# Another order of the same steps on all five engines of a decoder layer

**Profile.** How to read it: one execution, slowest core, us unless ns; L and a number is a source line. 1 busy time by engine, 2 the same in 40 slices (tenths; PEclk the granted TensorE clock), 3 DMA queues, 4 the chain that set the end, 5 groups by cost and what they waited for, 6 DMA issues and landing times.

```text
span 252.0 us, 3945 instructions; the slowest of 8 cores (247.4 to 252.0 us)
## 1 busy us (share of the span) xinstructions
PE 232.6 (92%) x1312; PEld 157.6 (63%) x1312; DVE 167.7 (67%) x560; ACT 119.4 (47%) x198; POOL 76.2 (30%) x76
## 2 busy tenths in 40 slices
PE   7678997998898798999999999999999999999992
PEld 7575683454657354666753445453588889998881
DVE  6599944686365989798399978747388661315045
ACT  2361414371271711185565658769966362532220
POOL 6004329568829450016960002521001010000003
PEclk9999997999999999999999999999999999999997
DMA  6863599559358395491079178251235533202004
GB/s 155 237 196 70 133 184 231 142 102 300 89 121 155 104 218 60 82 117 16 5 202 138 21 100 193 68 186 48 86 98 183 184 119 86 79 7 83 0 3 166
DMA packets 25956, 30.03 MB, mean 119 GB/s; under 512 B 3272, under 2 KB 15304, under 8 KB 25928
## 3 DMA queue, kind: packets, MB, share of 16 engines
q1 hardware_dynamic: 25936, 29.78, 49.6%
HBM read 23.71 MB, written 5.87 MB: 117 GB/s over the span
## 4 chain that ended last, share of the span: by engine, by line
PE 62%; DVE 5%; issue 2%; POOL 1%; ACT 1%; POOLq 0%; DVEq 0%
PE up L1133 12%; PE down L1149 11%; PE proj L939 7%; PE score L1075 7%; PE max L1047 6%; PE score L1078 5%; PE heads_ps L1100 4%; PE sums_ps L1100 4%; PE proj L1009 2%; DVE max L834 1%; PE proj L1014 1%; POOL wq L563 1%; DVE x_keep L923 1%; PE max L1075 1%; DVE e L920 1%
## 5 line engine op out<-in xcount | busy, mean ns | idle before, releaser
L834 DVE CUSTOM_DVE_ANT_0 max<-max,mask_q 128x256 f32<-128x256 f32 x128 | 50.3, 453 | 3.5 <-issue 3.4
L674 ACT ACTIVATE probs<-score,padc_f 128x512 f32<-128x512 f32 x56 | 36.9, 685 | 16.3 <-PE score L1078 14.0
L1133 PE MATMUL up<-xf,w0r 128*128 128x256 f32 (+1 forms) x224 | 33.1, 299 | 0.0
L1047 PE MATMUL max<-cross_k_blocks,q 128*128 128x512 f32 x64 | 30.4, 500 | 2.4 <-DVE cross_row_max L834 1.6
L1133 PEld LDWEIGHTS up<-xf,w0r 128*128 128x128 f32 x224 | 30.5, 190 | 3.3 <-ACT xf L690 0.8
L1149 PE MATMUL down<-w1r,hid 128*128 128x512 f32 x128 | 32.3, 394 | 0.0
L907 DVE CAST hid<-h 128x256 fp32r<-128x256 f16 (+1 forms) x28 | 8.6, 309 | 28.3 <-ACT h L701 25.3
L1075 PE MATMUL score<-cross_q_stack,cross_k_stack 97*128 97x512 f32 x56 | 25.6, 478 | 0.3 <-issue 0.2
L1149 PEld LDWEIGHTS down<-w1r,hid 128*128 128x128 f32 x128 | 23.1, 188 | 4.4 <-issue 0.3
L701 ACT ACTIVATE h<-up,bias 128x256 f16<-128x256 f32 (+1 forms) x28 | 13.9, 502 | 25.0 <-PE up L1133 23.7
L939 PE MATMUL proj<-wo,ht 128*128 128x512 f32 x96 | 24.0, 398 | 1.6 <-DVE ht L890 1.5
(11 more groups left out here) (144 smaller groups left out, 407.3 us busy)
## 6 DMA issues: line engine op xcount, KB each, us to landing
stage<-in_w SPq DMA_DIRECT2D x16, 512.0 KB, 3.9
self_q_stack<-self_q_rows SPq DMA_DIRECT2D x12, 256.0 KB, 7.0
cross_q_stack<-cross_q_rows SPq DMA_DIRECT2D x12, 256.0 KB, 7.4
self_q_rows<-q SPq DMA_DIRECT2D x8, 256.0 KB, 3.5
cross_q_rows<-q SPq DMA_DIRECT2D x8, 256.0 KB, 3.3
x_keep<-in_x SPq DMA_DIRECT2D x4, 256.0 KB, 5.9
probs<-in_self_wq SPq DMA_DIRECT2D x2, 512.0 KB, 10.1
stage<-in_ctx_t SPq DMA_DIRECT2D x2, 512.0 KB, 6.7
```

Source lines behind the costliest of these rows:

```text
L674: act.activation(probs[:, place, u % 4, :], score_bank(A, m, u)[1][:, :], ACT.Exp, bias=pad, scale=A.scale).then_inc(A.exp_done, 1)
L834: mx = dve.tensor_tensor_reduce(one, one, mask_q[m][:, qt, :], 1.0, -FLOOR, ALU.add, ALU.max, A.row_max[:, qt, blk + j, c:c + 1])
L1047: mm = pe.matmul(out, q_parts[m][0][:, c, qt * P:(qt + 1) * P], A.k_blocks[m][:, blk:blk + nb, 0:width], start=True, stop=not A.causal)
L1133: mm = pe.matmul(up_ps[n % 2][:, t0 * P:t1 * P], w0r[f // 4 % 3][h][:, k, f % 4 * P:(f % 4 + 1) * P], xf[:, k, t0 * P:t1 * P], start=(k == ...
```

**Timings so far.**

| what | value |
|---|---|
| time, median of 3 | 253.01 us |
| profiled execution, its span on the slowest core | 252.0 us |
| spans of the 8 cores | 247.4 to 252.0 us |
| TensorE busy | 232.6 us (92%) |
| VectorE busy | 167.7 us (67%) |
| ScalarE busy | 119.4 us (47%) |
| GpSimd busy | 76.2 us (30%) |
| DMA, over the span | 30.03 MB, mean 119 GB/s |

**Task.**

```python
x = x + self_attention(layernorm(x))          # 16 heads of 32, one key/value head, causal
x = x + cross_attention(layernorm(x), ctx)    # 32 heads of 16, 8 key/value heads, two masks
x = x + ffn(layernorm(x))                     # 512 -> 2048 -> 512, exact gelu, float16 in and between

def self_attention(x):
    qkv = x @ Wqkv.T + b; q, k, v = split(qkv)
    scores = where(causal, q @ k.T / sqrt(32), min)
    return softmax(scores) @ v @ out_w.T + out_b

def cross_attention(X, enc):
    q, k, v = X @ Wq.T + bq, enc @ Wk.T + bk, enc @ Wv.T + bv
    scores = where(causal_mask | padding_mask, -inf, q @ k.T / sqrt(16))
    return softmax(scores) @ v @ Wo.T + bo

def ffn(x):
    D = gelu(float16(x) @ W0.T + bias0).astype(float16)
    return (D @ W1.T + bias1).astype(float16)
```

**Change tried.** All five lists are written in another order. The functions behind the step names, the buffers and the semaphores are the same. The start of each list, and the end of GpSimd's, ScalarE's, VectorE's and TensorE's:

```diff
 SYNC_ORDER = """
-load_x 0, load_chunk 0-2, load_biases S, load_masks, load_chunk 3, load_x 1, load_chunk 4, stack_k S0, load_pads, spill_q S0,
-load_output_bias S, spill_shift S0.0, load_chunk 5, stack_q S0.0, stack_shift S0.0, spill_shift S0.1, stack_q S0.1, stack_shift S0.1,
+load_chunk 0-2, load_x 0, load_biases S, load_chunk 3-4, load_x 1, load_masks, load_pads, load_biases C, stack_k S0, spill_q S0,
+load_output_bias S, load_chunk 5-6, stack_q S0.0, spill_shift S0.0, stack_q S0.1, stack_shift S0.0, spill_shift S0.1, stack_shift S0.1,
...
 POOL_ORDER = """
-set_blocks, set_causal, root S0, split_low 3, root S1, split_low 4, bias_residual S0.0, split_low 5, query_mask 0, set_ones 0,
-query_mask 1, bias_residual S0.1, split_low 6, k_spread C0, split_low 7-8, root C0, hold_for_spread S0, split_low 9, bias_residual S1.0,
-set_ones 1, clear_stack 0, bias_residual S1.1, clear_stack 1, root C1, bias_residual C0.0, k_spread C1, bias_residual C0.1,
-hold_for_spread S1, split_low 10-11, head_low C0.0-1, bias_residual C1.0-1, ffn_root 0.0.1, ffn_root 1.0, ffn_root 1.1
+set_blocks, set_causal, root S0-1, split_low 3-5, query_mask 0-1, split_low 6, bias_residual S0.0, set_ones 0, bias_residual S0.1,
+bias_residual S1.0, split_low 7-8, bias_residual S1.1, k_spread C0, root C0, split_low 9, clear_stack 0-1, root C1, k_spread C1, split_low
+10-11, set_ones 1, head_low C0.0, bias_residual C0.0, head_low C0.1, bias_residual C0.1, bias_residual C1.0-1, ffn_root 0.0.1, ffn_root
+1.0, ffn_root 1.1, hold_for_spread S0-1
...
 SCALAR_ORDER = """
-turned_high S0.0, split_high 0, turned_high S0.1, split_high 1-2, v_bias S0, k_high S0, q_high S0.0, split_high 3, q_high S0.1,
-turned_high S1.0-1, shift_copy S0.0, split_high 4, k_high S1, v_bias S1, shift_copy S0.1, split_high 5, q_high S1.0-1, exponential S0.0-6,
+split_high 0, turned_high S0.0-1, split_high 1-2, k_high S0, v_bias S0, q_high S0.0-1, split_high 3, turned_high S1.0-1, split_high 4,
+k_high S1, shift_copy S0.0, v_bias S1, q_high S1.0, split_high 5, shift_copy S0.1, q_high S1.1, split_high 6, exponential S0.0-3,
...
-split_high 27, gelu 26-27
+split_high 23, gelu 11-15, split_high 24-25, gelu 16-25, split_high 26, gelu 26-27, split_high 27
...
 VECTOR_ORDER = """
-norm_stats S0, clear_blocks 0, norm_apply S0, turned_low S0.0, split_low 0, turned_low S0.1, split_low 1, set_idents, split_low 2,
-k_low S0, k_spread S0, v_for_use S0, set_masks, norm_stats S1, q_low S0.0, max_scan S0.0, q_low S0.1, max_scan S0.1-2, norm_apply S1,
-max_scan S0.3-4, shifts S0.0, max_scan S0.5-7, turned_low S1.0-1, max_scan S0.8-9, clear_blocks 1, k_low S1, max_scan S0.10-11,
+clear_blocks 0-1, norm_stats S0, norm_apply S0, set_idents, split_low 0, turned_low S0.0-1, split_low 1-2, k_low S0, set_masks, v_for_use
+S0, norm_stats S1, q_low S0.0, k_spread S0, norm_apply S1, q_low S0.1, max_scan S0.0-2, turned_low S1.0-1, max_scan S0.3-5, shifts S0.0,
+max_scan S0.6, k_spread S1, k_low S1, max_scan S0.7-10, v_for_use S1, max_scan S0.11, shifts S0.1, max_scan S1.0, q_low S1.0, max_scan
...
-split_low 27, hidden 27
+hidden 23, split_low 26, hidden 24-27, split_low 27
...
 TENSOR_ORDER = """
-turn S0.0-1, k_project S0, q_begin S0.0, q_finish S0.0, v_turn S0, q_project S0.1, max_unit S0.0-4, turn S1.0-1, max_unit S0.5-7,
-shift_turn S0.0, max_unit S0.8-9, k_project S1, max_unit S0.10-11, q_project S1.0, v_turn S1, shift_turn S0.1, q_project S1.1,
+turn S0.0-1, k_project S0, q_begin S0.0, q_finish S0.0, v_turn S0, q_project S0.1, max_unit S0.0-1, turn S1.0, max_unit S0.2, turn S1.1,
+max_unit S0.3-4, k_project S1, max_unit S0.5-6, q_project S1.0, shift_turn S0.0, max_unit S0.7-10, v_turn S1, max_unit S0.11, max_unit
...
-down 17-18, up 20-22, down 19-20, up 23-24, down 21-23, up 25, down 24, up 26-27, down 25
+17, down 15-16, up 18-21, down 17, up 22, down 18-20, up 23-26, down 21-22, up 27, down 23-25
```

More of the change, by code:

```diff
@@ L94 @@
 SYNC_ORDER = """
-load_x 0, load_chunk 0-2, load_biases S, load_masks, load_chunk 3, load_x 1, load_chunk 4, stack_k S0, load_pads, spill_q S0,
-load_output_bias S, spill_shift S0.0, load_chunk 5, stack_q S0.0, stack_shift S0.0, spill_shift S0.1, stack_q S0.1, stack_shift S0.1,
-load_chunk 6, load_biases C, spill_q S1, stack_k S1, load_chunk 7, spill_shift S1.0, load_chunk 8, stack_q S1.0, stack_shift S1.0,
-spill_k C0, load_chunk 9, spill_shift S1.1, stack_q S1.1, stack_shift S1.1, load_chunk 10, stack_k C0, spill_q C0, load_chunk 11,
@@ L99 @@
-stack_q C0.0, spill_shift C0.0, stack_shift C0.0, spill_k C1, load_output_bias C, stack_q C0.1, spill_shift C0.1, stack_shift C0.1,
-spill_q C1, stack_k C1, stack_q C1.0, spill_shift C1.0, stack_shift C1.0, stack_q C1.1, load_chunk 12-13, spill_shift C1.1, load_chunk 14,
-stack_shift C1.1, load_chunk 15, load_ffn_biases, load_chunk 16-27
+load_chunk 0-2, load_x 0, load_biases S, load_chunk 3-4, load_x 1, load_masks, load_pads, load_biases C, stack_k S0, spill_q S0,
+load_output_bias S, load_chunk 5-6, stack_q S0.0, spill_shift S0.0, stack_q S0.1, stack_shift S0.0, spill_shift S0.1, stack_shift S0.1,
@@ new lines @@
+load_chunk 7-8, spill_shift S1.0, spill_q S1, stack_k S1, stack_q S1.0, load_chunk 9, stack_q S1.1, stack_shift S1.0, spill_shift S1.1,
+load_chunk 10, stack_shift S1.1, spill_k C0, spill_q C0, stack_k C0, load_output_bias C, load_chunk 11, stack_q C0.0-1, spill_shift C0.0,
+stack_shift C0.0, load_ffn_biases, spill_shift C0.1, stack_shift C0.1, spill_q C1, spill_k C1, load_chunk 12-13, stack_q C1.0, stack_k C1,
+spill_shift C1.0, stack_shift C1.0, stack_q C1.1, load_chunk 14-15, spill_shift C1.1, stack_shift C1.1, load_chunk 16-27
@@ L112 @@
[L112 to L119, removed]
@@ L120 @@
-ffn_turned 2, gelu 11, ffn_turned 3, gelu 12-14, split_high 24, gelu 15-18, split_high 25, gelu 19, split_high 26, gelu 20-25,
-split_high 27, gelu 26-27
+split_high 0, turned_high S0.0-1, split_high 1-2, k_high S0, v_bias S0, q_high S0.0-1, split_high 3, turned_high S1.0-1, split_high 4,
+k_high S1, shift_copy S0.0, v_bias S1, q_high S1.0, split_high 5, shift_copy S0.1, q_high S1.1, split_high 6, exponential S0.0-3,
+shift_copy S1.0, exponential S0.4-9, split_high 7, head_high S0.0, exponential S0.10-11, k_high C0, split_high 8-9, head_high S0.1,
@@ new lines @@
+shift_copy S1.1, exponential S1.0, v_bias C0, exponential S1.1-3, turned_high C0.0-1, q_high C0.0, exponential S1.4-5, head_high S1.0,
+q_high C0.1, exponential S1.6-8, k_high C1, exponential S1.9-11, shift_copy C0.0, head_high S1.1, exponential C0.0-1, v_bias C1,
+exponential C0.2-3, split_high 10, exponential C0.4-8, turned_high C1.0-1, exponential C0.9-10, q_high C1.0, split_high 11, shift_copy
+C0.1, q_high C1.1, exponential C0.11-25, shift_copy C1.0, exponential C0.26-31, exponential C1.0-3, head_high C0.0, exponential C1.4-6,
@@ new lines @@
+split_high 12-13, exponential C1.7, head_high C0.1, exponential C1.8-12, shift_copy C1.1, exponential C1.13, split_high 14, exponential
+C1.14-15, split_high 15, exponential C1.16-23, head_high C1.0, split_high 16, exponential C1.24-31, ffn_turned 0-1, split_high 17-18, gelu
+0-2, split_high 19, gelu 3-4, head_high C1.1, gelu 5-6, split_high 20-21, ffn_turned 2, gelu 7-8, split_high 22, ffn_turned 3, gelu 9-10,
+split_high 23, gelu 11-15, split_high 24-25, gelu 16-25, split_high 26, gelu 26-27, split_high 27
@@ L122 @@
 """
 VECTOR_ORDER = """
-norm_stats S0, clear_blocks 0, norm_apply S0, turned_low S0.0, split_low 0, turned_low S0.1, split_low 1, set_idents, split_low 2,
-k_low S0, k_spread S0, v_for_use S0, set_masks, norm_stats S1, q_low S0.0, max_scan S0.0, q_low S0.1, max_scan S0.1-2, norm_apply S1,
-max_scan S0.3-4, shifts S0.0, max_scan S0.5-7, turned_low S1.0-1, max_scan S0.8-9, clear_blocks 1, k_low S1, max_scan S0.10-11,
-k_spread S1, shifts S0.1, v_for_use S1, max_scan S1.0-1, q_low S1.0, max_scan S1.2-3, q_low S1.1, max_scan S1.4-6, invert S0.0,
@@ L128 @@
[L128 to L135, removed]
@@ L136 @@
-split_low 16, hidden 0, invert C1.1, hidden 1, split_low 17, normalise C1.1, hidden 2, split_low 18, head_low C1.1, add_residual C1.0,
-split_low 19, hidden 3-4, ffn_stats 1.0, hidden 5-6, split_low 20-21, hidden 7, add_residual C1.1, ffn_stats 1.1, ffn_norm 1.0,
-hidden 8-9, split_low 22, hidden 10, ffn_norm 1.1, split_low 23, hidden 11-16, split_low 24, hidden 17-22, split_low 25-26, hidden 23-26,
-split_low 27, hidden 27
+clear_blocks 0-1, norm_stats S0, norm_apply S0, set_idents, split_low 0, turned_low S0.0-1, split_low 1-2, k_low S0, set_masks, v_for_use
@@ new lines @@
+S0, norm_stats S1, q_low S0.0, k_spread S0, norm_apply S1, q_low S0.1, max_scan S0.0-2, turned_low S1.0-1, max_scan S0.3-5, shifts S0.0,
+max_scan S0.6, k_spread S1, k_low S1, max_scan S0.7-10, v_for_use S1, max_scan S0.11, shifts S0.1, max_scan S1.0, q_low S1.0, max_scan
+S1.1, q_low S1.1, max_scan S1.2-4, shifts S1.0, max_scan S1.5, invert S0.0, max_scan S1.6-8, normalise S0.0, max_scan S1.9, k_low C0,
```

(49 more changed lines are left out.)

**Forecast.** The prediction took the kernel as bound by TensorE almost everywhere, with busy time unchanged. It added 6 us for the later start to 253 and took off 1.5 for idle time won back: 257.5 us, 252 to 262 in 8 of 10 cases.

**Effect.** Run time went up by 16.2%.

The changed kernel takes 294.1 us (293.7 to 294.5), the kernel before beside it 252.9 and 253.0 us. The ratio is 1.162, with a 95% interval of 1.159 to 1.165: 41 us slower.

What follows compares the result with a forecast made beforehand.

Steps and rivals of the forecast that it cites:

- The start: First 24 us: x lands at 11 to 12 us instead of 3.6 behind three weight chunks, first maximum about 6 us later.
- the new order may win back 1 to 2: From 24 to 235 us: earlier loads and turns recover 1 to 2 of TensorE's 8.5 us of idle time.
- the busy time stays, and the sum is one of idle time: Whole kernel: no step is added or dropped, so TensorE's busy time is unchanged and only idle time counts.
- may add a microsecond: Two smaller losses, about 1 us: GpSimd no longer held during VectorE's key spread, and a lower clock after a longer idle start.
- 253 + 6 - 1.5: Whole kernel: time before, plus the later start, minus idle time won back, about 257.5 us.
- The rival at its named price: Transfers share engines evenly, x lands near 7 us, start loses 1 to 2, middle wins 3: 251.5 us; within 2% had 0.45.
- GpSimd's hold while VectorE spreads the keys: At VectorE's key spread: GpSimd is no longer held, one of two smaller losses that together may add a microsecond.

**Why the prediction was wrong.**

The prediction was 257.5 us with a range of 252 to 262, and "slower by over 2%" had the highest chance. The kernel is slower, but by 41 us and not by 4.5; the range was missed by 32 us.

**The main cause.** SyncE issues all transfers, and its new order puts large ones ahead of small ones that TensorE is waiting for. With SyncE's new list as the only change the kernel took 293.1 us beside 251.4 for the kernel before, as much as with all five lists (294.1 beside 253.0). The 16 KB of softmax shifts of the first cross-attention tile took 12.1 us right behind six query stacks of 256 KB, and 1.4 us before, when nothing large was in flight; TensorE idled for 10.7 us in front of the scores that need them. With one of the two tiles' stacks (three of the six transfers) put behind the shifts again they took 8.4 us, TensorE idled for 6.8 us and the kernel took 288.6 us. Both halves of the list do this: with the spills and stacks alone in the new order the kernel took 272.5 us beside 252.8, and with the loads from outside alone in the new order 276.4 us.

**The start was right.** It was said that x lands at 11 to 12 us instead of 3.6 and that the first row maximum comes about 6 us late. The norm began at 11.2 us and the maximum 6.4 us late. With x alone moved behind the three weight chunks the kernel took 258.6 us, 7.2 us more than before. The 6 us that the sum gave to the start are nearly the price of this one move.

**The step that failed: "the new order may win back 1 to 2" of the later idle time.** The sum took the later idle time (8.5 us from 24 to 235 us) as the most that the reordering could change there. That is a bound on a gain and none on a loss. TensorE's idle time grew by 30 us over the whole span, and no more than 6 of it lie ahead of the first row maximum; the rest lies behind, in waits for shift rows above all (20.2 us, and 1.0 us before). The new list has it in plain sight: `stack_q C0.0-1, spill_shift C0.0`, two tiles' query stacks ahead of the first cross shift where there was one, and `load_chunk 14-15, spill_shift C1.1`, two feed-forward chunks ahead of the last shift. The prediction looked at one list's first line and not at what each small transfer now stands behind.

**The second failed step: "the busy time stays, and the sum is one of idle time".** The work stayed, the busy time did not: 242.5 us instead of 232.6 for the same 1312 matmuls. Behind the long waits the granted clock was at or near its lower level: 0.50 (1.2 of 2.4 GHz) from 129 to 134 us, right behind the 10.7 us pause, and 1.00 from 139 us on; 0.61 from 181 to 188 us, behind the second such pause. The Trainium skill (TensorE: Matmul & The Clock Gate, The HAM clock gate) states that the clock is halved when the engine has been idle and returns with sustained work; the trace agrees, as these windows show. The prediction named a lower clock, together with GpSimd no longer being held, as losses that "may add a microsecond", and then left even that out: 253 + 6 - 1.5 has no term for it, and with it the sum would have been 258.5 us. The growth of the busy time is 9.9 us on the slowest core, a quarter of the whole loss, and 11.4 us in the median of the eight cores. That all of it is the clock is argued, not shown, as no run changes the clock alone: the mean granted clock of the slowest core fell from 0.988 to 0.913, and TensorE's busy time times the missing share of the clock, an estimate from windows of 2 us, grew by 12.9 us, enough for all of it. In the kernel with only the spills and stacks reordered it is 8.5 of 18.3 us on the slowest core, and 6.1 us in the median of the cores.

**The rival at its named price did not come.** The strongest way to a time that is not slower had x landing near 7 us because the transfers share the engines evenly. x landed at 11.2 us, behind the weights, and the shift rows behind the stacks. The Trainium skill (DMA: Bandwidth & Descriptors, Queues, rings and completion order) states that each DMA engine takes the descriptors of one ring in their order. By that rule a small transfer of the same issuer waits for what was issued ahead of it, and the 12.1 us against 1.4 agree.

**What the other lists do.** The lists of TensorE, VectorE, ScalarE and GpSimd in the new order, with SyncE's old list, took 275.2 us, 23.8 us more than the kernel before. Two parts of it were seen. TensorE waits 6.6 us for the first exponentials, because ScalarE's new list converts a weight chunk ahead of them that the old SyncE list loads late. And some operations of VectorE are slower where other work of GpSimd runs beside them: one of those that make the low part of the heads took 2.29 us instead of 0.68, and TensorE's waits for these are 4.7 us together instead of 1.5. That GpSimd slows them is argued from the times at which the two ran; no run takes its work away. Beside SyncE's new list the four lists add nothing that these runs separate: each of the two kernels is 41 to 42 us above the kernel before as measured beside it. How the rest of the 23.8 us divides among the four lists was not tried, and neither was GpSimd's hold while VectorE spreads the keys, the other half of the prediction's microsecond.

**What to carry to other kernels.**

An order list for the engine that issues the transfers is a queue: for each small transfer that a compute engine waits for, add up the bytes issued just ahead of it that are still in flight and divide by the bandwidth of that stretch, and issue the bulk only behind it or long before it. When every engine is at its place and one is 92% busy, the idle time that is left bounds what a reordering can win, and says nothing about what it can lose. Price a pause of TensorE of several microseconds above its own length: here the work behind a pause of 10.7 us ran for 5 us at half the clock.

**What the runs showed that was not expected.**

- A wait of only 3.8 us was followed by 6.3 us at a granted clock of 0.52 (spills and stacks in the new order). On the slowest core of that kernel added idle and added busy time cost about the same, 9.8 and 8.5 us.
- The late x costs 7.2 us in the time, while its kernel's busy time grew little (231.7 us in the median of the cores, 230.3 before), though the clock was 0.57 from 14.6 to 20 us of the same start in the changed kernel. Most of the price there was the pause itself.
- The costs of two sets of lists do not add: 41.7 us for SyncE's list, 23.8 us for the other four, 41 us for all. The two halves of SyncE's own list do, nearly: 19.7 and 23.6 us alone, 41.7 together.
